# A graph layer on one core: GpSimd takes over h for tiles 1 to 15, chunk 0 in three pieces, the last self term after the main products

## The chip, the cores and the metric

The kernel runs on one core of a Trainium2 chip. The metric is device time in microseconds (us). The kernel before takes 735.01 us, the median of three runs (734.35 to 735.67). The profiled execution took 734.65 us, of which 732.7 us lie between the first and the last instruction in the trace (the span).

## The reference

All in fp32, with 8192 nodes, 128 features and a dense 8192 x 8192 matrix adj:

```python
h = jnp.maximum(_layernorm(x, axis=-1), 0.0)
neigh = adj @ h
W_self, W_neigh = W[:, :128], W[:, 128:]
out = x + h @ W_self.T + neigh @ W_neigh.T + b
```

Nearly all the work is adj @ h.

## The kernel before, in words

**Splitting.** TensorE multiplies in fp32r. To keep fp32 accuracy each operand is split in a high part (rounded by a cast) and a low part (value minus high part), and three products are added up in PSUM: h_hi x a_hi, h_lo x a_hi and h_hi x a_lo. So each piece of adj costs three matmul passes, one cast on ScalarE (L241; a_hi) and one subtraction of two SBUF operands on VectorE (L319; a_lo).

**Tiles and chunks.** h has 64 tiles of 128 rows. adj comes in 256 chunks of 128 x 2048 numbers, 1 MB each, all loaded by SyncE's queue. A chunk feeds 4 banks of 512 columns, 12 matmuls: 4 on L455, 4 on L458, 4 on L464, in this order. In the first 128 chunks two successive chunks belong to one tile of h (ORDER, L25), so chunk 2t is the first that needs tile t. In the second 128 chunks all of h is there already, and strips of 512 output columns are finished one after the other: their sums are projected with W_neigh, and a self term (h transposed, made from x and stored norms) is added.

**Buffers.** Five chunks of raw data (RAW), three of a_hi (HI), two of a_lo (LO). SyncE loads chunk c only when a_lo of chunk c-5 is made (L173). ScalarE's cast of chunk c waits for the load, and for TensorE to be done with chunk c-3 (L240); VectorE's subtraction of chunk c waits for that cast and for TensorE to be done with chunk c-2 (L318).

**Making h.** Tiles are treated in batches (BATCHES, L46): four of four tiles, then six of eight. For a batch VectorE takes means and variances (gather, L331), ScalarE a square root (root, L243), VectorE a reciprocal and four Newton steps (invert, L345), which give a scale and a shift per row. Then, part by part (PARTS, L55), ScalarE makes h = relu(x * scale + shift), one instruction a tile (normal, L248), and casts it to h_hi (L268); VectorE subtracts to h_lo (L369). Parts were 1, 1, 2, 2 and 2 tiles, then 4 each.

**Order.** Each engine runs its own list in the order in which it is written out, and an instruction that waits holds up all behind it on that engine. Loops over chunk numbers place the h work: ScalarE does the h work of a part that begins at tile a behind its cast of chunk 2a-2 (L295), VectorE's low part comes behind the subtraction of chunk 2a-1 (L428). GATHER and INVERT_AT (L47 to L52) say behind which chunk statistics, root and inversion come. TensorE waits for h_hi and h_lo of a part at its first tile (L533 to L536).

**Begin and end.** TensorE first runs 13 matmuls on zeros (L500). Chunks 0 and 1 are split in halves of two banks (split_half, half_lo), so that work begins early. In the last chunks the self term of the last strip (last_self_term, L479, 6 matmuls of 256 columns) stands between chunks 254 and 255 (L556). After chunk 255 ScalarE copies the last sums out in two halves (L308), TensorE projects them (L560), VectorE adds (L447), SyncE stores.

**GpSimd** does nothing in the first 337 us; later it broadcasts a row of norms per strip (L221) and stores strips (L228).

Of the kernel before, what the change touches and what calls it, by code (L numbers as in the profile page):

```python
# [46 lines left out]
GATHER = {1: (4, 6), 2: (6, 8), 6: (8, 10), 10: (10, 12), 14: (12, 14), 17: (14, 16)}  # L47
# [12 lines left out]

HALVED = 2


def count(c):

    return 2 * (c + 1) if c < HALVED else c + 1 + HALVED

# [17 lines left out]
def graph_layer(nc, x, x_t, adj, w_t, bias, norms, out):  # L85
    with ExitStack() as ctx:
# [55 lines left out]
        h_ready = sem("h_ready")  # L142
        h_hi_ready = sem("h_hi_ready")
# [16 lines left out]
        half_ready = sem("half_ready")  # L160

# [3 lines left out]
        def _(sp):  # L165
# [22 lines left out]
            for c in range(CHUNKS):  # L188
# [7 lines left out]
                if c == NORMS_AT:  # L196
                    sp.wait_ge(norm_ready, len(BATCHES))
# [18 lines left out]
        def _(pool):  # L216
# [6 lines left out]

            spread(0)
# [6 lines left out]
        def _(act):  # L231
            def split_half(n):
                half = slice(n % 2 * CHUNK // 2, (n % 2 + 1) * CHUNK // 2)
                act.wait_ge(raw_loaded[n // 2], loads(n // 2))
                nc.scalar.copy(a_hi[:, n // 2, half], raw[:, n // 2, half]).then_inc(hi_ready, 1)  # L235
# [15 lines left out]

            def normalise(k):
                a, b = PARTS[k]
                place = slice(a % AHEAD, a % AHEAD + b - a)
                i = [n for n, (first, last) in enumerate(BATCHES) if first <= a < last][0]
                act.wait_ge(norm_ready, i + 1)
                if b > AHEAD:

                    act.wait_ge(h_lo_ready, sum(last <= b - AHEAD for _, last in PARTS))
                if b - a == 1:  # L260
                    normal(h_hi[:, a, :], a).then_inc(h_hi_ready, 1)
                    normal(h[:, a, :], a).then_inc(h_ready, 1)
                else:
                    for t in range(a, b):
                        mm = normal(h[:, t % AHEAD, :], t)
                    mm.then_inc(h_ready, 1)
                    act.wait_ge(h_ready, k + 1)
                    nc.scalar.copy(h_hi[:, a:b, :], h[:, place, :]).then_inc(h_hi_ready, 1)  # L268
# [37 lines left out]
            act.wait_ge(h_lo_ready, len(PARTS))  # L306
# [5 lines left out]
        def _(dve):  # L312
# [32 lines left out]
            def invert(i):  # L345
# [3 lines left out]
                dve.wait_ge(std_ready, i + 1)  # L349
                nc.vector.reciprocal(y, std[:, a:b]).then_inc(newton_step, 1)  # L350
# [11 lines left out]
            def normalised_lo(k):  # L362
# [89 lines left out]
        def _(pe):  # L452
# [51 lines left out]
            for half in ((0, 1), (2, 3)):  # L504
                pe.wait_ge(hi_ready, half[0] // 2 + 1)
                for n in half:
                    nc.tensor.matmul(psum[n][:], h_hi[:, 0, :], a_hi[:, 0, n * BANK:(n + 1) * BANK],
                                     start=True, stop=False)
                pe.wait_ge(h_lo_ready, 1)
                for n in half:  # L510
                    nc.tensor.matmul(psum[n][:], h_lo[:, 0, :], a_hi[:, 0, n * BANK:(n + 1) * BANK],
                                     start=False, stop=False)
                pe.wait_ge(lo_ready, half[0] // 2 + 1)
                for n in half:
# [4 lines left out]
            pe.wait_ge(hi_ready, 3)
            for n in range(4):  # L520
                if n == 2:
                    pe.wait_ge(hi_ready, 4)
                nc.tensor.matmul(psum[4 + n][:], h_hi[:, 0, :], a_hi[:, 1, n * BANK:(n + 1) * BANK],
                                 start=True, stop=False)
# [5 lines left out]
            for c in range(HALVED, CHUNKS):  # L530
                if c < FIRST:
                    t, e = ORDER[c]
                    for k, (a, _) in enumerate(PARTS):  # L533
                        if e == 0 and t == a:
                            pe.wait_ge(h_hi_ready, k + 1)
                            pe.wait_ge(h_lo_ready, k + 1)  # L536
# [13 lines left out]
                for q in range(GROUPS):  # L550
                    if c == finish_at(q) + 6:
# [3 lines left out]
                        else:  # L555
                            last_self_term()  # L556
# [33 lines left out]
```

## Time and profile before

| | before |
|---|---|
| median of three runs | 735.01 us |
| profiled execution, its time | 734.65 us |
| its span | 732.7 us |
| TensorE busy | 726.3 us (99%), 3185 matmuls |
| VectorE busy | 671.1 us (92%) |
| ScalarE busy | 541.5 us (74%) |
| GpSimd busy | 57.5 us (8%) |
| granted TensorE clock | 1.00 throughout |
| moved by DMA | 281.82 MB, mean 385 GB/s; 415 to 424 GB/s from 5 to 60 us |

A row of the table is the share of the span in which an engine worked on an instruction; busy shares are means over stages, and what a stage is worth is read from the waits in it. Lines (L319) are lines of the kernel before.

### The profile page before, as it was taken

To read this page: it belongs to the slowest core of one execution; us is meant where nothing else is said; L and a number is where in the kernel's file an instruction comes from. 1 tells how busy PE (TensorE), PEld (TensorE's weight loads), DVE (VectorE), ACT (ScalarE), POOL (GpSimd) and SP (SyncE) were. 2 spreads that over 40 slices of the span, in tenths; PEclk is the share of its full clock that TensorE was granted. 3 is DMA by queue.
4 is the path that set the end of the run, shared out by engine and by line. 5 is a ranking of instruction groups with operands and counts; after the bars stand their busy time and mean duration, and the time that the engine had idled before them with its cause. 6 is when DMAs were issued, how large, how long until landed. Compare 5 with 4: busy or idle time off the path is not lost.

```text
span 732.7 us, 8329 instructions
## 1 busy us (share of the span) xinstructions
PE 726.3 (99%) x3185; PEld 597.9 (82%) x3185; DVE 671.1 (92%) x547; ACT 541.5 (74%) x386; POOL 57.5 (8%) x35
## 2 busy tenths in 40 slices
PE   8999999999999999999999999999999999999998
PEld 6778888888888888888888888888888888888886
DVE  7999999999999999998899998999999999999985
ACT  7788777887778788777777666677666776667663
POOL 0000000000000000001020220112202122021200
PEclk9999999999999999999999999999999999999999
DMA  9999999999999999998999999999999999999991
GB/s 372 418 420 420 404 405 414 376 411 413 368 420 388 407 398 392 379 394 323 422 420 391 402 384 393 382 378 410 371 392 385 381 399 378 386 412 380 370 384 47
DMA packets 42919, 281.82 MB, mean 385 GB/s; under 512 B 5280, under 2 KB 5792, under 8 KB 10112
## 3 DMA queue, kind: packets, MB, share of 16 engines
q1 hardware_dynamic: 41680, 277.37, 95.4%
q0 software_dynamic: 1200, 3.93, 1.3%
q8 instruction: 25, 0.41, 0.2%
q14 instruction: 14, 0.11, 0.0%
HBM read 277.02 MB, written 4.26 MB: 384 GB/s over the span
## 4 chain that ended last, share of the span: by engine, by line
PE 96%; DVE 1%; ACT 1%; DMA 1%; issue 0%; SPq 0%; ACTq 0%
PE bank L464 31%; PE bank L455 31%; PE bank L458 31%; DVE a_lo L319 1%; DMA raw<-adj_in 1%; ACT a_hi L235 1%; PE bank L492 0%; PE bank L475 0%; PE bank L494 0%; PE bank L477 0%; PE bank L493 0%; PE bank L476 0%; ACT a_hi L241 0%; DVE a_lo L328 0%; DVE strip_sb L447 0%
## 5 line engine op out<-in xcount | busy, mean ns | idle before, releaser
L319 DVE TENSOR_TENSOR a_lo<-raw,a_hi 128x2048 fp32r<-128x2048 f32 x254 | 584.2, 2314 | 46.3 <-PE bank L464 30.4
L241 ACT CAST a_hi<-raw 128x2048 fp32r<-128x2048 f32 x254 | 484.8, 1916 | 169.4 <-PE bank L464 132.4
L464 PE MATMUL bank<-a_lo,h_hi 128*128 128x512 f32 x1020 | 273.5, 390 | 0.6 <-DVE a_lo L319 0.6
L455 PE MATMUL bank<-a_hi,h_hi 128*128 128x512 f32 x1016 | 271.6, 389 | 0.0
L458 PE MATMUL bank<-a_hi,h_lo 128*128 128x512 f32 x1016 | 271.6, 389 | 0.0
L464 PEld LDWEIGHTS bank<-a_lo,h_hi 128*128 128x128 f32 x1020 | 190.8, 188 | 42.4 <-DVE a_lo L319 3.3
L458 PEld LDWEIGHTS bank<-a_hi,h_lo 128*128 128x128 f32 x1016 | 190.7, 188 | 39.6
L455 PEld LDWEIGHTS bank<-a_hi,h_hi 128*128 128x128 f32 x1016 | 190.7, 188 | 39.6
L221 POOL PARTITION_BROADCAST base<-base x16 | 48.8, 3052 | 448.5 <-DMA base<-norms 337.4
L249 ACT ACTIVATE h<-base,shift,rstd 128x128 f32<-128x128 f32 x64 | 26.6, 484 | 0.0
L228 POOL DMA_DIRECT2D out<-strip_sb x15 | 8.5, 568 | 199.3 <-DVE strip_sb L400 199.3
L333 DVE BATCH_NORM_STATS2 moments<-base 128x6 f32<-128x128 f32 x64 | 17.1, 285 | 2.2 <-DMA base<-x_in 2.2
L337 DVE BATCH_NORM_AGGREGATE mean_var<-moments 128x2 f32<-128x6 f32 x64 | 10.1, 176 | 1.8
L400 DVE SCALAR_TENSOR_TENSOR strip_sb<-bank,bias_col,strip_sb 128x512 f32<-128x512 f32 x15 | 11.2, 745 | 0.0
L369 DVE TENSOR_TENSOR h_lo<-h,h_hi 128x512 fp32r<-128x512 f32 (+2 forms) x19 | 11.1, 587 | 0.0
L387 DVE TENSOR_TENSOR base<-base 128x512 f32<-128x512 f32 x16 | 11.0, 685 | 0.0
L382 DVE TENSOR_TENSOR base<-strip_sb,base 128x512 f32<-128x512 f32 x16 | 11.0, 685 | 0.0
L393 DVE SCALAR_TENSOR_TENSOR ht_lo<-base,ht_hi 128x512 fp32r<-128x512 f32 x16 | 10.9, 679 | 0.0
L268 ACT CAST h_hi<-h 128x512 fp32r<-128x512 f32 (+1 forms) x17 | 9.9, 584 | 0.5
L374 DVE TENSOR_TENSOR n_lo<-bank,n_hi 128x512 fp32r<-128x512 f32 x15 | 10.3, 685 | 0.0
L280 ACT ACTIVATE ht_hi<-base 128x512 fp32r<-128x512 f32 x16 | 10.0, 626 | 0.0
L246 ACT ACTIVATE std<-var_eps 128x8 f32<-128x8 f32 (+1 forms) x10 | 2.1, 206 | 9.1 <-DVE var_eps L343 9.1
(52 smaller groups left out, 108.8 us busy)
## 6 DMA issues: line engine op xcount, KB each, us to landing
raw<-adj_in SPq DMA_DIRECT2D x256, 1024.0 KB, 7.4
strip_sb<-x_t_in SPq DMA_DIRECT2D x16, 256.0 KB, 7.1
out<-strip_sb POOLq DMA_DIRECT2D x15, 256.0 KB, 6.7
base<-x_in SPq DMA_DIRECT2D x6, 512.0 KB, 8.7
base<-x_in SPq DMA_DIRECT2D x4, 256.0 KB, 9.3
base<-norms SPq DMA_DIRECT2D x16, 4.0 KB
out<-strip_sb SPq DMA_DIRECT2D x2, 128.0 KB, 1.8
w<-w_t_in SPq DMA_DIRECT2D x2, 64.0 KB, 6.1
```

The source lines that it names most:

```text
L221: nc.gpsimd.partition_broadcast(rows.rearrange("p n j -> p (n j)"), row[:, q % 2, :, :].rearrange("p n j -> p (n j)")).then_inc(rows_ready, 1)
L241: nc.scalar.copy(a_hi[:, c % HI, :], raw[:, c % RAW, :]).then_inc(hi_ready, 1)
L249: return nc.scalar.activation(place, base[:, t, :], ACT.Relu, bias=shift[:, t:t + 1], scale=rstd[:, t:t + 1])
L319: nc.vector.tensor_tensor(a_lo[:, c % LO, :], raw[:, c % RAW, :], a_hi[:, c % HI, :].bitcast(F32), ALU.subtract).then_inc(lo_ready, 1)
L333: stats = nc.vector.bn_stats(moments[:, t, :], base[:, t, :])
L369: nc.vector.tensor_tensor(h_lo[:, a:b, :], h[:, place, :], h_hi[:, a:b, :].bitcast(F32), ALU.subtract).then_inc(h_lo_ready, 1)
L382: nc.vector.tensor_tensor(scaled, strip_sb[:, q % SLOTS, :], rows[:, 0, :], ALU.mult).then_inc(scaled_ready, 1)
L387: nc.vector.tensor_tensor(scaled, scaled, rows[:, 1, :], ALU.add).then_inc(shifted_ready, 1)
L400: nc.vector.scalar_tensor_tensor(out=slot, in0=work[:], scalar=bias_col[:], in1=slot, op0=ALU.add, op1=ALU.add).then_inc(out_ready, 1)
L455: nc.tensor.matmul(bank[:], h_hi[:, tile, :], a_hi[:, c % HI, n * BANK:(n + 1) * BANK], start=first, stop=False)
L458: nc.tensor.matmul(bank[:], h_lo[:, tile, :], a_hi[:, c % HI, n * BANK:(n + 1) * BANK], start=False, stop=False)
L464: mm = nc.tensor.matmul(bank[:], h_hi[:, tile, :], a_lo[:, c % LO, n * BANK:(n + 1) * BANK], start=False, stop=last)
```

## The change

- The h work of tiles 1 to 15 moves to GpSimd: scaling and shifting (one instruction a tile), the maximum with zero (one a part), and the subtraction that gives h_lo. ScalarE keeps the cast to h_hi, now behind a wait for GpSimd's h. Parts become (0, 1), (1, 4) and fours from there. For tile 0 ScalarE makes h_hi directly, GpSimd makes h, VectorE h_lo.
- The Newton steps of batches 1, 2 and 3 (tiles 4 to 15) move to GpSimd, six small instructions a batch; VectorE keeps the reciprocal. Statistics of tiles 4 to 7 come behind chunks 2 and 3 instead of 1 and 2.
- Chunk 0 is split in pieces of 1, 1 and 2 banks, chunk 1 in two halves as before. For the first bank TensorE runs the product with h_lo last.
- last_self_term comes after chunk 255.

The core of the diff:

```diff
-GATHER = {1: (4, 6), 2: (6, 8), 6: (8, 10), 10: (10, 12), 14: (12, 14), 17: (14, 16)}
+GATHER = {2: (4, 6), 3: (6, 8), 6: (8, 10), 10: (10, 12), 14: (12, 14), 17: (14, 16)}
-INVERT_AT = {i: c + (2 if i < 4 else 1) for i, c in GATHERED.items()}
+INVERT_AT = {i: c + (2 if i in (2, 3) else 1) for i, c in GATHERED.items()}
-PARTS = [(0, 1), (1, 2), (2, 4), (4, 6), (6, 8)] + [(a, a + PER) for a in range(8, TILES, PER)]
+PARTS = [(0, 1), (1, 4)] + [(a, a + PER) for a in range(4, TILES, PER)]
+BY_POOL = 5
+POOL_BATCHES = (1, 2, 3)
+PIECES = [(0, 0, 1), (0, 1, 2), (0, 2, 4), (1, 0, 2), (1, 2, 4)]
...
+            def invert(i):
+                a, b = BATCHES[i]
+                v, y, z = var_eps[:, a:b], guess[:, a:b], scratch[:, a:b]
+                n = 4 * (i - 1)
+                pool.wait_ge(guess_ready, i)
+                nc.gpsimd.tensor_tensor(z, v, y, ALU.mult).then_inc(pool_step, 1)
+                nc.gpsimd.tensor_scalar(shift[:, a:b], mean_var[:, a:b, 0], -1.0, None, ALU.mult)
+                pool.wait_ge(pool_step, n + 1)
+                nc.gpsimd.tensor_tensor(z, z, y, ALU.mult).then_inc(pool_step, 1)
+                pool.wait_ge(pool_step, n + 2)
+                nc.gpsimd.tensor_scalar(z, z, -1.0, 3.0, ALU.mult, ALU.add).then_inc(pool_step, 1)
+                pool.wait_ge(pool_step, n + 3)
+                nc.gpsimd.tensor_tensor(rstd[:, a:b], z, y, ALU.mult).then_inc(pool_step, 1)
+                pool.wait_ge(pool_step, n + 4)
+                nc.gpsimd.tensor_tensor(shift[:, a:b], shift[:, a:b], rstd[:, a:b], ALU.mult).then_inc(pool_norm_ready, 1)
+
+            def normalise(k):
...
+                for t in range(a, b):
+                    mm = nc.gpsimd.tensor_scalar(h[:, t % AHEAD, :], base[:, t, :], rstd[:, t:t + 1], shift[:, t:t + 1],
+                                                 ALU.mult, ALU.add)
+                mm.then_inc(pool_scaled, 1)
+                pool.wait_ge(pool_scaled, k + 1)
+                nc.gpsimd.tensor_scalar(h[:, place, :], h[:, place, :], 0.0, None, ALU.max).then_inc(pool_ready, 1)
+
+            def normalised_lo(k):
...
+                pool.wait_ge(h_hi_ready, k + 1)
+                nc.gpsimd.tensor_tensor(h_lo[:, a:b, :], h[:, place, :], h_hi[:, a:b, :].bitcast(F32),
+                                        ALU.subtract).then_inc(pool_lo_ready, 1)
+
+            normalise(0)
+            normalise(1)
+            normalised_lo(1)
+            for k in range(2, BY_POOL):
+                invert(k - 1)
+                normalise(k)
+                normalised_lo(k)
...
             root(0)
-            split_half(0)
-            normalise(0)
-            split_half(1)
-            split_half(2)
-            normalise(1)
-            split_half(3)
+            split_piece(0)
+            normalise_first()
+            split_piece(1)
+            split_piece(2)
+            split_piece(3)
+            normalise(1)
+            split_piece(4)
...
+                if k < BY_POOL:
+                    act.wait_ge(pool_ready, k + 1)
...
+                if i in POOL_BATCHES:
+                    nc.vector.reciprocal(y, std[:, a:b]).then_inc(guess_ready, 1)
+                    return
...
             invert(0)
-            half_lo(0)
+            piece_lo(0)
             normalised_lo(0)
-            half_lo(1)
-            half_lo(2)
-            normalised_lo(1)
-            half_lo(3)
+            for n in range(1, len(PIECES)):
+                piece_lo(n)
...
-                        else:
-                            last_self_term()
+
+            last_self_term()
```

## Rows read from the trace of the kernel before

**Rows 1.** Waits of TensorE: instruction, releaser, total us, times, longest us.
```profile
PE bank L507 <- ACT h_hi L249: 0.7, 1, 0.7
PE bank L464 <- DVE a_lo L319: 0.6, 2, 0.4
```

**Rows 2.** Timeline of TensorE: start us, us, instruction, count, idle before. Chunks 1, 8, 16, 24, 25.
```profile
13.00 1.07 PE L464 MATMUL bank<-a_lo,h_hi 128*128 128x512 f32 x4
...
30.96 1.07 PE L455 MATMUL bank<-a_hi,h_hi 128*128 128x512 f32 x4
...
53.60 1.08 PE L455 MATMUL bank<-a_hi,h_hi 128*128 128x512 f32 x4
...
75.48 1.07 PE L455 MATMUL bank<-a_hi,h_hi 128*128 128x512 f32 x4
...
78.20 1.07 PE L455 MATMUL bank<-a_hi,h_hi 128*128 128x512 f32 x4
```

**Rows 3.** VectorE's groups, 0 to 60 us: busy us, mean ns, idle before.
```profile
L319 DVE TENSOR_TENSOR a_lo<-raw,a_hi 128x2048 fp32r<-128x2048 f32 x17 | 38.6, 2289 | 2.0 <-ACT a_hi L241 1.9
L328 DVE TENSOR_TENSOR a_lo<-raw,a_hi 128x1024 fp32r<-128x1024 f32 x4 | 4.8, 1225 | 1.2 <-ACT a_hi L235 1.1
L333 DVE BATCH_NORM_STATS2 moments<-base 128x6 f32<-128x128 f32 x16 | 3.7, 282 | 2.2 <-DMA base<-x_in 2.2
L337 DVE BATCH_NORM_AGGREGATE mean_var<-moments 128x2 f32<-128x6 f32 x16 | 1.9, 164 | 0.2
L369 DVE TENSOR_TENSOR h_lo<-h,h_hi 128x512 fp32r<-128x512 f32 x1 | 0.7, 684 | 0.0
L352 DVE TENSOR_TENSOR scratch<-var_eps,guess 128x4 f32<-128x4 f32 x3 | 0.5, 161 | 0.1
```

**Rows 4.** ScalarE's groups, 0 to 60 us, same columns.
```profile
L241 ACT CAST a_hi<-raw 128x2048 fp32r<-128x2048 f32 x18 | 34.2, 1913 | 8.6 <-DMA raw<-adj_in 6.7 <-PE bank L464 1.9
L249 ACT ACTIVATE h<-base,shift,rstd 128x128 f32<-128x128 f32 x12 | 5.2, 485 | 0.0
L268 ACT CAST h_hi<-h 128x512 fp32r<-128x512 f32 x1 | 0.6, 621 | 0.0
```

**Rows 5.** Timeline of GpSimd: a memset, the second and the third broadcast.
```profile
0.25 0.09 POOL L583 MEMSET const-float32-0.0<- 128x1 f32 x1 [0.25 <-issue]
...
366.11 3.20 POOL L221 PARTITION_BROADCAST base<-base  x1 [25.53 <-DVE base L387]
...
388.07 1.30 POOL L221 PARTITION_BROADCAST base<-base  x1 [5.67 <-DVE base L387]
```

**Rows 6.** Timeline of VectorE around these two broadcasts.
```profile
365.86 2.29 DVE L319 TENSOR_TENSOR a_lo<-raw,a_hi 128x2048 fp32r<-128x2048 f32 x1
368.06 3.25 DVE L319 TENSOR_TENSOR a_lo<-raw,a_hi 128x2048 fp32r<-128x2048 f32 x1
...
388.41 2.96 DVE L319 TENSOR_TENSOR a_lo<-raw,a_hi 128x2048 fp32r<-128x2048 f32 x1
```

**Rows 7.** Timeline of ScalarE (casts of chunks 6 and 12) and VectorE (reciprocal, batch 1).
```profile
22.32 1.92 ACT L241 CAST a_hi<-raw 128x2048 fp32r<-128x2048 f32 x1 [1.24 <-DMA raw<-adj_in]
...
39.28 1.91 ACT L241 CAST a_hi<-raw 128x2048 fp32r<-128x2048 f32 x1 [0.70 <-DMA raw<-adj_in]
...
21.11 0.17 DVE L350 RECIPROCAL guess<-std 128x4 f32<-128x4 f32 x1
```

**Rows 8.** Timeline of the end: TensorE and ScalarE.
```profile
724.64 0.28 PE L486 MATMUL bank<-ht_hi,w_hi 128*128 128x256 f32 x1
...
725.36 1.09 PE L455 MATMUL bank<-a_hi,h_hi 128*128 128x512 f32 x4
...
728.30 0.65 ACT L308 COPY h<-bank 128x256 f32<-128x256 f32 x2 [6.93 <-PE bank L464]
...
728.73 1.13 PE L560 MATMUL bank<-h,w 128*128 128x256 f32 x4 [0.46 <-ACT h L308]
```

**Rows 9.** TensorE's groups: the 13 matmuls on zeros.
```profile
L500 PE MATMUL bank<-a_lo 128*128 128x512 f32 x13 | 5.3, 589 | 1.4 <-DVE a_lo L313 1.4
```

More of the change, by code:

```diff
@@ L59 @@
 CONSTS_AT = 60
+PIECES = [(0, 0, 1), (0, 1, 2), (0, 2, 4), (1, 0, 2), (1, 2, 4)]
 HALVED = 2
 def count(c):
-    return 2 * (c + 1) if c < HALVED else c + 1 + HALVED
+    return sum(p[0] <= c for p in PIECES) + max(0, c + 1 - HALVED)
 def loads(c):
@@ L231, in _, with split_piece @@
         def _(act):
[L232 to L235, printed above, removed]
+            def split_piece(n):
+                c, first, last = PIECES[n]
+                piece = slice(first * BANK, last * BANK)
+                act.wait_ge(raw_loaded[c], loads(c))
+                nc.scalar.copy(a_hi[:, c, piece], raw[:, c, piece]).then_inc(hi_ready, 1)
             def split_hi(c):
@@ L254, in normalise @@
                 place = slice(a % AHEAD, a % AHEAD + b - a)
[L255 to L262, printed above, removed]
-                else:
+                if k < BY_POOL:
+                    act.wait_ge(pool_ready, k + 1)
+                else:
+                    i = [n for n, (first, last) in enumerate(BATCHES) if first <= a < last][0]
+                    act.wait_ge(norm_ready, i + 1 - len(POOL_BATCHES))
+                    act.wait_ge(*low_of(k - 2))
                     for t in range(a, b):
@@ L266, in normalise @@
                     mm.then_inc(h_ready, 1)
[L267 to L268 removed]
+                    act.wait_ge(h_ready, k - BY_POOL + 1)
+                nc.scalar.copy(h_hi[:, a:b, :], h[:, place, :]).then_inc(h_hi_ready, 1)
             def bring_sum(q):
@@ L320, in split_lo, with piece_lo @@
                                         ALU.subtract).then_inc(lo_ready, 1)
-            def half_lo(n):
-                c, half = n // 2, slice(n % 2 * CHUNK // 2, (n % 2 + 1) * CHUNK // 2)
+            def piece_lo(n):
+                c, first, last = PIECES[n]
+                piece = slice(first * BANK, last * BANK)
                 dve.wait_ge(hi_ready, n + 1)
-                if n == 2:
+                if c == 1:
                     dve.wait_ge(warmed, 1)
-                nc.vector.tensor_tensor(a_lo[:, c, half], raw[:, c, half], a_hi[:, c, half].bitcast(F32),
+                nc.vector.tensor_tensor(a_lo[:, c, piece], raw[:, c, piece], a_hi[:, c, piece].bitcast(F32),
                                         ALU.subtract).then_inc(lo_ready, 1)
@@ L503, in _ @@
             pe.wait_ge(h_hi_ready, 1)
-            for half in ((0, 1), (2, 3)):
-                pe.wait_ge(hi_ready, half[0] // 2 + 1)
-                for n in half:
+            for p, (_, first, last) in enumerate(PIECES[:3]):
+                pe.wait_ge(hi_ready, p + 1)
+                for n in range(first, last):
                     nc.tensor.matmul(psum[n][:], h_hi[:, 0, :], a_hi[:, 0, n * BANK:(n + 1) * BANK],
                                      start=True, stop=False)
[L509 to L514, printed above, removed]
+                if p:
+                    for n in range(first, last):
+                        nc.tensor.matmul(psum[n][:], h_lo[:, 0, :], a_hi[:, 0, n * BANK:(n + 1) * BANK],
+                                         start=False, stop=False)
+                pe.wait_ge(lo_ready, p + 1)
+                for n in range(first, last):
                     mm = nc.tensor.matmul(psum[n][:], h_hi[:, 0, :], a_lo[:, 0, n * BANK:(n + 1) * BANK],
                                           start=False, stop=False)
+                if not p:
+                    pe.wait_ge(h_lo_ready, 1)
+                    nc.tensor.matmul(psum[0][:], h_lo[:, 0, :], a_hi[:, 0, 0:BANK], start=False, stop=False)
             mm.then_inc(chunk_used, 1)
[L519 to L524, printed above, removed]
+            for p, (_, first, last) in enumerate(PIECES[3:], 3):
+                pe.wait_ge(hi_ready, p + 1)
+                for n in range(first, last):
+                    nc.tensor.matmul(psum[4 + n][:], h_hi[:, 0, :], a_hi[:, 1, n * BANK:(n + 1) * BANK],
+                                     start=True, stop=False)
             for n in range(4):
```

39 lines of the change are left out of this document (32 added, 7 removed).

## The prediction

> **What bounds the kernel now.** I read the busy shares first, then TensorE's waits, its timeline, the groups of VectorE and ScalarE in the first 60 us, last GpSimd's broadcasts. TensorE has hardly any idle time once it runs: two waits for an a_lo, 0.6 us in all, and 0.7 us ahead of the first real product [rows 1]. A chunk costs 12 matmuls; where nothing stalls they follow at 78.20-75.48 = 2.72 us, 0.907 for each of the three products (chunks 24 and 25 [rows 2]). From there TensorE alone sets the pace. So only three things can move the time: when TensorE reaches chunk 24, stalls after it (untouched), and the few us behind the last matmul. Chunks 8, 16 and 24 begin at 30.96, 53.60 and 75.48: 22.64 us from 8 to 16, 0.88 more than 8 x 2.72; 0.12 more from 16 to 24 [rows 2]. VectorE is the tight helper there: a whole a_lo takes 2.29 us of the 2.72 (the next starts 2.20 after it), and statistics of two tiles 0.75 more [rows 3, 6]. ScalarE has room: 1.91 us a chunk [rows 4].
>
> **How GpSimd and VectorE share.** The broadcast at 388.07 took 1.30 us; the one at 366.11, which came 0.25 us after an a_lo had started, took 3.20, and ended 1.15 us after that a_lo's end at 368.15 [rows 5, 6]. The a_lo behind it, due at 368.06, took 3.25 instead of 2.29, and the one at 388.41, under the short broadcast, 2.96 [rows 6]. I read: a GpSimd instruction that comes while an a_lo runs waits for its end, and the next a_lo waits for it. An instruction with one SBUF operand (the statistics) has no such row.
>
> The Trainium skill ("SBUF — State Buffer", section "Who interferes with whom") states this as a lock on a read port that VectorE shares with GpSimd, held for a whole instruction when VectorE reads two SBUF operands and GpSimd reads SBUF. The broadcasts agree (1.30 against 3.20 us); that it holds for GpSimd's arithmetic no run here shows. By it the sum is the one below, without it that of rival A.
>
> **Prices on GpSimd.** No row shows its arithmetic. Between the memset (0.09 us for one column) and the free broadcast (1.30 us for 1024 columns) lies about 1.2 ns a column plus 0.1 [rows 5]. So I take 0.25 for scaling one tile, 0.8 for the maximum over 512 columns with its wait, 1.3 for a subtraction of 512 columns (1024 read), 0.2 for a step on four columns. From below: a step at 0.09. From above: VectorE's 0.16 per small step and ScalarE's 0.49 per tile, which doubles the chain [rows 3, 4].
>
> **Part 1, the start.** The first cast is 512 instead of 1024 columns, a quarter of 1.91 [rows 4], so h_hi and TensorE's first product come some 0.45 us earlier. But ScalarE's list now has a wait for h of tiles 1 to 3 ahead of the second half of chunk 1. GpSimd's list to there: 2 instructions for tile 0, 3 scalings, a maximum. VectorE runs pieces of 0.7, 0.7 and 1.23 us [rows 3], with GpSimd's scalings one by one between them; by this they end at 7.3, 8.9 and 10.35, and the maximum (0.55) gets in behind the third: 10.9. ScalarE's cast of 384 columns (0.5), then the last half (1.0): 12.4. GpSimd's low part (1.0) gets in ahead of VectorE's last piece, which ends at 14.2 (12.1 + 1.0 + 1.1 or so). Chunk 1's third product begins at 14.25, not 13.00 [rows 2]: +1.25. Chunk 2 begins at 15.15. VectorE's a_lo of chunk 2 ends at 16.5, two statistics (0.75), a_lo 3 to 19.5, two more with what closes the batch (0.9), a_lo 4 to 22.65; TensorE wants that at 15.15 + 5.44 + 1.81 = 22.4, 0.25 lost. Chunk 6 begins at 15.15 + 4 x 2.72 + 0.25 = 26.3.
>
> **Part 2, batch 1 (tiles 4 to 7).** Removed from VectorE: four Newton steps (0.8) and two low parts (0.84); from ScalarE: four h tiles, 1.7. Both lay beside TensorE's work. Added: GpSimd's chain of 6 small steps, 4 scalings, a maximum, and ScalarE's wait for it directly behind its cast of chunk 6. Behind that waiting instruction stands the cast of chunk 7, and behind that all of chunk 7.
> The reciprocal comes behind a_lo of chunk 4, at 22.8 (21.11 before [rows 7]). a_lo of chunk 5 holds GpSimd to 25.0; two steps get in, a_lo of chunk 6 runs 25.2 to 27.45; then two statistics (0.75), which leave GpSimd alone, and after them VectorE has nothing, as ScalarE stands since 24.4. Four steps to 28.25, four scalings 29.25, maximum 30.05, cast to h_hi (0.62 [rows 4]) 30.7, cast of chunk 7 32.65. TensorE was due there at 26.3 + 2.72 = 29.0: a stall of 3.65, and 0.5 more for its a_lo (2.29 against the 1.81 of two products). Chunk 8 begins at 26.3 + 5.44 + 4.15 = 35.9 instead of 30.96: **+4.95**. The low part (1.3 on GpSimd) lies beside the cast of chunk 7.
>
> **Part 3, batch 2 (tiles 8 to 11).** From here VectorE's a_lo starts 0.3 us behind the end of the chunk that frees its buffer. With T the end of chunk 10: reciprocal (behind a_lo 12) T+2.75, two steps, a_lo 13 from T+3.1 to 5.4, one step in the gap, a_lo 14 to 8.05, then free: three steps 0.6, scalings 1.0, maximum 0.8 = T+10.45; casts 0.62 and 1.95: T+13.05. Due at T+10.88. ScalarE has stood since T+4.9. Stall 2.2 + 0.5 = 2.7. The removed work also takes away what stalled chunks 8 to 16 before, 0.88 [rows 2]: net **+1.8**.
>
> **Part 4, batch 3 (tiles 12 to 15).** Here three chunks lie between reciprocal and wait instead of two. With T the end of chunk 17: two steps by T+3.1, the others beside statistics of tiles 16 and 17 (5.35 to 6.15), a_lo 21 to 8.45, one scaling, a_lo 22 to 10.95, three scalings and the maximum to 12.5, casts to T+15.1; due T+13.6: 1.5 + 0.5, less the 0.12 of before: **+1.9**.
>
> **Part 5, the end.** The six matmuls of the last self term take 725.36-724.64 = 0.72 us ahead of chunk 255 [rows 8]. Behind it they run while ScalarE copies: copy at 727.58, projection possible at 728.01, TensorE free at 728.11. Gain 0.72-0.10 = **0.62**. If the projection had to wait for all that is behind, the gain would be 0; below 0 nothing, as no work is added.
>
> **Sum.** 4.95 + 1.8 + 1.9 - 0.62 = 8.0 us. On the profiled 734.65 (span 732.7 and 1.95 around it) that is 742.7; this execution lies 0.36 below the median, so 743.0. Loads don't add to it: during a stall the five raw buffers fill up. Bounds: with steps at 0.09 some eight steps a batch save about 0.1 each and scalings and maximum some 0.4, 3.6 in all: 739; with the upper prices 2.2 us a batch more, 749.5.
>
> **The rivals.**
> A. GpSimd's arithmetic does not wait for a_lo, and TensorE ends faster. For it: these are other instructions than the broadcast, and without waits the chain of batch 1 takes 6 x 0.2 + 1.0 + 0.8 = 3.0 us from 21.3, so h is there at 24.3, when ScalarE gets to it (cast from 22.32, 1.92 long [rows 7]). Then ScalarE and VectorE only lose work. What remains is DMA: chunk 12 can't start before its arrival at 39.28 [rows 7] plus cast (1.92) and a_lo (2.29) less 1.81 for two products, about 41.75. Chunk 16 then starts at 52.63 instead of 53.60, 0.97 earlier, and 0.12 goes before chunk 24. 735.01 - 1.1 - 0.62 = 733.3. Against it: the two broadcasts. It decides if the wait per GpSimd instruction is under some 0.3 us.
> B. GpSimd never waits, only a_lo waits for GpSimd (388.41: 2.96 [rows 6]). A batch holds VectorE up for at most 1.0 + 1.0 + 0.7 + 1.3 = 4.0 us, some 3.5 without what falls beside statistics, and saves it 1.6; 1.9 more, 5.7 in three batches. VectorE's idle time ahead of a_lo was 3.2 us in the first 60 [rows 3]; 2.5 are left over, less 0.62 at the end: 736.9. Against it: 3.20 against 1.30 [rows 5].
> C. The forecast, and TensorE's clock falls in the stalls. No row shows that after the first us: the granted clock is 1.00 everywhere. But the 13 first matmuls took 5.3 us, 0.41 each against 0.227 [rows 9]; such a start again costs 13 x 0.18 = 2.4 us after each stall, two of them 748.
>
> The Trainium skill ("TensorE: Matmul & The Clock Gate", Part 1) says the clock goes from 2.4 to 1.2 GHz when TensorE has idled for a while; by it C is possible in the longest stall.
>
> **How the numbers follow.** Forecast 0.60 (743.0; its own range 739 to 749.5), C 0.08, A 0.19, B 0.13. A change under 0.2%, 1.5 us, can't be told from none. Faster than 733.5 is A but for its upper edge, 0.18; within 0.2%, to 736.5, lie that edge and most of B's lower half, 0.10; the rest is slower, 0.72. The range holds A, B, the forecast and C's lower part: 733 to 750.
>
> **What would show it.** In the trace after: GpSimd's steps of 128x4 that seem to last 1 to 2 us when they meet an a_lo, and under 0.3 beside statistics; ScalarE's cast to h_hi of tiles 4 to 7 at about 30 us behind an idle of some 5 us; TensorE waiting for casts of chunks 7, 15 and 23 (about 3.7, 2.2 and 1.5 us); chunk 24 beginning near 84 us. At the end the self term between chunk 255 and L560, with L560 0.1 us behind the copy. It would be wrong if h of tiles 4 to 7 is ready by the end of ScalarE's cast of chunk 6.

## The result, and the profile after

The change takes **754.76 us** (median of four runs, 754.21 to 756.35) against 735.18 in the same comparison: ratio 1.0271, 95% interval 1.0253 to 1.0289. So it is slower by 19.6 us, as forecast in direction, but by two and a half times the 8 us forecast, and beyond the end of the range at 750. The profiled execution has a span of 753.1 us, 20.4 more than before.

TensorE's timeline after the change, with the starts of chunks 2, 6, 7, 8, 15, 16, 23 and 24 (idle time and its releaser in brackets), which answers to [rows 2]:

```profile
19.38 1.07 PE L526 MATMUL bank<-a_hi,h_hi 128*128 128x512 f32 x4
...
30.82 1.07 PE L526 MATMUL bank<-a_hi,h_hi 128*128 128x512 f32 x4
...
38.53 2.08 PE L526 MATMUL bank<-a_hi,h_hi 128*128 128x512 f32 x4 [4.83 <-ACT a_hi L307]
...
43.82 1.13 PE L526 MATMUL bank<-a_hi,h_hi 128*128 128x512 f32 x4
...
66.34 1.20 PE L526 MATMUL bank<-a_hi,h_hi 128*128 128x512 f32 x4 [3.24 <-ACT a_hi L307]
...
70.54 1.38 PE L526 MATMUL bank<-a_hi,h_hi 128*128 128x512 f32 x4
...
92.59 1.20 PE L526 MATMUL bank<-a_hi,h_hi 128*128 128x512 f32 x4 [2.51 <-ACT a_hi L307]
...
95.95 1.08 PE L526 MATMUL bank<-a_hi,h_hi 128*128 128x512 f32 x4
```

Chunk 24 begins 95.95 - 75.48 = 20.47 us later than before; nearly all is lost by then. (In this execution 0.7 us more goes near 370 us, behind a cast of ScalarE that waits 2.04 us for its load. That is why the span grew by 20.4 us although the end gains something, as shown below.) The loss is there in steps: 5.48 at chunk 2 (13.90 before), 12.86 at chunk 8 (30.96), 16.94 at chunk 16 (53.60), 20.47 at chunk 24. TensorE waits exactly where the forecast put the waits, for ScalarE's casts of chunks 7, 15 and 23: 4.83, 3.24 and 2.51 us instead of 3.65, 2.2 and 1.5. New is how long the chunk behind a wait takes: chunk 7 takes 43.82 - 38.53 = 5.29 us, chunk 15 4.20 and chunk 23 3.36, where 2.72 is the pace.

Why ScalarE is late: its waits after the change, 6 to 100 us (instruction, releaser, total us, times, longest).

```profile
ACT h_hi L336 <- POOL h L273: 26.1, 4, 7.4
ACT a_hi L307 <- PE bank L535: 10.3, 11, 2.0
```

Four casts to h_hi wait 26.1 us for GpSimd's maximum. And GpSimd's own timeline (L245 to L254 are the six Newton steps, L269 the scalings, L273 the maximum, L279 the low part), the start and batch 1, with VectorE's a_lo of chunks 5 and 6 in front of the batch:

```profile
9.13 0.44 POOL L269 TENSOR_SCALAR h<-base,rstd,shift 128x128 f32<-128x128 f32 x1 [8.69 <-issue]
9.65 0.57 POOL L273 TENSOR_SCALAR h<-h 128x128 f32<-128x128 f32 x1
10.22 3.96 POOL L269 TENSOR_SCALAR h<-base,rstd,shift 128x128 f32<-128x128 f32 x3
14.27 1.17 POOL L273 TENSOR_SCALAR h<-h 128x384 f32<-128x384 f32 x1
...
27.01 4.46 DVE L388 TENSOR_TENSOR a_lo<-raw,a_hi 128x2048 fp32r<-128x2048 f32 x2
...
27.17 2.16 POOL L245 TENSOR_TENSOR scratch<-var_eps,guess 128x4 f32<-128x4 f32 x1 [10.11 <-DVE guess L421]
29.30 2.26 POOL L246 TENSOR_SCALAR shift<-mean_var 128x4 f32<-128x4 f32 x1
31.53 0.20 POOL L248 TENSOR_TENSOR scratch<-scratch,guess 128x4 f32<-128x4 f32 x1
31.82 0.20 POOL L250 TENSOR_SCALAR scratch<-scratch 128x4 f32<-128x4 f32 x1
...
32.69 1.76 POOL L269 TENSOR_SCALAR h<-base,rstd,shift 128x128 f32<-128x128 f32 x4
34.54 1.49 POOL L273 TENSOR_SCALAR h<-h 128x512 f32<-128x512 f32 x1
36.76 1.26 POOL L279 TENSOR_TENSOR h_lo<-h,h_hi 128x512 fp32r<-128x512 f32 x1 [0.73 <-ACT h_hi L336]
```

Two things are to be seen. A step on four columns takes 0.20 us when VectorE runs statistics or nothing, and 2.16 or 2.26 us when an a_lo runs: those two lie under the a_lo of chunks 5 and 6. And the first scaling starts at 9.13 us, though the shift that it waits for was there at 6.08 and no VectorE instruction with two operands ran after 7.65; the profile calls this idle time "issue", waiting for nothing that it shows.

The granted clock after the change (columns: stretch, its length, busy us and count of PE, PEld, DVE, ACT, POOL, then PEclk, DMA share, GB/s), in the first chunks, chunk 7, chunk 15 and the stretch between:

```profile
10.60:15.20 4.60, 4.52 (x11) 3.59 (x12) 2.99 (x4) 0.00 (x0) 4.51 (x4) 0.50 1.03 423
...
38.50:43.80 5.30, 5.27 (x12) 4.13 (x13) 4.49 (x2) 3.59 (x2) 0.00 (x0) 0.50 0.31 109
43.80:62.90 19.10, 19.10 (x85) 15.62 (x83) 15.22 (x16) 9.69 (x6) 7.66 (x11) 1.00 0.99 386
...
66.30:70.50 4.20, 4.16 (x12) 3.06 (x13) 4.17 (x2) 3.60 (x2) 0.00 (x0) 0.68 0.27 39
```

Before, the clock was 1.00 throughout. Now it is 0.50, that is 1.2 of 2.4 GHz, behind the longest wait, and partly so behind the one ahead of chunk 15; behind the shortest, ahead of chunk 23, it stays at 1.00. So the rival C of the prediction came on top of the forecast.

The end went as forecast. Timeline, answering to [rows 8]:

```profile
747.64 1.07 PE L535 MATMUL bank<-a_lo,h_hi 128*128 128x512 f32 x4
748.55 0.28 PE L557 MATMUL bank<-ht_hi,w_hi 128*128 128x256 f32 x1
...
748.75 0.65 ACT L377 COPY h<-bank 128x256 f32<-128x256 f32 x2 [6.19 <-PE bank L535]
...
749.14 0.28 PE L559 MATMUL bank<-ht_lo,w_hi 128*128 128x256 f32 x1
749.26 1.04 PE L633 MATMUL bank<-h,w 128*128 128x256 f32 x4
```

From the last a_lo product to the projection it is 749.26 - 747.64 = 1.62 us (727.20 to 728.73, 1.53, before): 0.09 more, for 0.72 saved ahead of it: a gain of 0.63 in all.

### The profile page after: what moved, and what is told of

Its sections match the earlier page's. It is cut to its first block, busy times and chain, and to the rows that moved or that the text cites. A ratio compares the mean times of both kernels' runs of the same rounds, so it can differ in the third digit from the quotient of the medians.

```text
span 753.1 us, 8339 instructions
## 1 busy us (share of the span) xinstructions
PE 734.0 (97%) x3185; PEld 602.4 (80%) x3185; DVE 667.4 (89%) x530; ACT 534.6 (71%) x369; POOL 95.0 (13%) x78
## 4 chain that ended last, share of the span: by engine, by line
PE 82%; DVE 6%; POOL 5%; DMA 3%; ACT 2%; issue 2%; SPq 0%; ACTq 0%; DVEq 0%; POOLq 0%
PE bank L535 27%; PE bank L526 26%; PE bank L529 26%; DVE a_lo L388 5%; DMA raw<-adj_in 3%; ACT a_hi L307 2%; POOL h L269 2%; POOL h L273 1%; POOL scratch L248 1%; PE bank L564 0%; PE bank L547 0%; PE bank L563 0%; PE bank L546 0%; PE bank L565 0%; PE bank L548 0%
## 5 line engine op out<-in xcount | busy, mean ns | idle before, releaser
L526 PE MATMUL bank<-a_hi,h_hi 128*128 128x512 f32 x1016 | 273.3, 391 | 10.6 <-ACT a_hi L307 10.6
L526 PEld LDWEIGHTS bank<-a_hi,h_hi 128*128 128x128 f32 x1016 | 191.5, 189 | 52.1 <-ACT a_hi L307 12.2
L336 ACT CAST h_hi<-h 128x512 fp32r<-128x512 f32 (+1 forms) x16 | 9.8, 614 | 26.5 <-POOL h L273 26.1
L315 ACT ACTIVATE h<-base,shift,rstd 128x128 f32<-128x128 f32 x48 | 19.8, 484 | 0.0
L269 POOL TENSOR_SCALAR h<-base,rstd,shift 128x128 f32<-128x128 f32 x16 | 11.8, 750 | 9.0 <-issue 8.7
L455 DVE TENSOR_TENSOR base<-strip_sb,base 128x512 f32<-128x512 f32 x16 | 10.9, 684 | 0.0
L460 DVE TENSOR_TENSOR base<-base 128x512 f32<-128x512 f32 x16 | 10.9, 684 | 0.0
L466 DVE SCALAR_TENSOR_TENSOR ht_lo<-base,ht_hi 128x512 fp32r<-128x512 f32 x16 | 10.9, 679 | 0.0
L442 DVE TENSOR_TENSOR h_lo<-h,h_hi 128x512 fp32r<-128x512 f32 (+1 forms) x13 | 8.2, 634 | 2.7 <-POOL h L273 2.7
```

The lines of the kernel that those rows point to most:

```text
L269: mm = nc.gpsimd.tensor_scalar(h[:, t % AHEAD, :], base[:, t, :], rstd[:, t:t + 1], shift[:, t:t + 1], ALU.mult, ALU.add)
L315: return nc.scalar.activation(place, base[:, t, :], ACT.Relu, bias=shift[:, t:t + 1], scale=rstd[:, t:t + 1])
L455: nc.vector.tensor_tensor(scaled, strip_sb[:, q % SLOTS, :], rows[:, 0, :], ALU.mult).then_inc(scaled_ready, 1)
L460: nc.vector.tensor_tensor(scaled, scaled, rows[:, 1, :], ALU.add).then_inc(shifted_ready, 1)
L526: nc.tensor.matmul(bank[:], h_hi[:, tile, :], a_hi[:, c % HI, n * BANK:(n + 1) * BANK], start=first, stop=False)
```

## The experiments

The times, each beside the kernel before on the same chip:

| run | us | ratio (95%) | chunk 6 | chunk 24 |
|---|---|---|---|---|
| before | 735.18 | | 25.52 | 75.48 |
| the change | 754.76 | 1.0271 (1.0253 to 1.0289) | 30.82 | 95.95 |
| end_only | 734.29 | 0.9991 (0.9982 to 1.0) | 25.65 | 75.29 |
| no_pool | 733.92 | 0.9987 (0.9978 to 0.9996) | 25.71 | 75.55 |
| no_pool_gather | 734.24 | 0.9986 (0.9977 to 0.9994) | 26.23 | 75.93 |
| start_only | 739.99 | 1.0075 (1.0061 to 1.0089) | 31.93 | 80.89 |
| batches_only | 750.26 | 1.0210 (1.0193 to 1.0227) | 26.74 | 90.94 |
| warm | 755.39 | 1.0287 (1.0273 to 1.0301) | 31.88 | 97.25 |
| quiet | 758.46 (one run) | | | |
| filler | 753.83 | 1.0254 (1.0239 to 1.0269) | 33.41 | 95.57 |
| stats_lo | 741.89 (one run) | | 31.29 | 83.08 |
| newton_only | 747.79 | 1.0169 (1.0151 to 1.0187) | 31.47 | 90.09 |
| hlow_only | 751.89 | 1.0233 (1.0215 to 1.0250) | 31.11 | 93.26 |
| early | 749.44 | 1.0187 (1.0171 to 1.0203) | 31.32 | 91.25 |

Chunk starts are those of the profiled execution, one of each kernel.

### Without GpSimd: end_only and no_pool

end_only, on the kernel before:

```diff
                         if q < LAST:
                             self_term(q)
                             project(q)
-                        else:
-                            last_self_term()
+            last_self_term()
```

> The kernel before, with last_self_term behind chunk 255 and nothing else. Theory (the end step of the forecast): 0.62 us faster, 734.5; the last copy starts 0.7 us earlier and L560 waits 0.1 us for the self term. Rival (the end is set by something else, or the matmuls behind the last product hold up its signal): no change or up to 0.1 us slower.

Measured 734.29 against 734.78, 0.5 us less; the interval reaches to 1.0, so the times alone don't settle it. The trace does: from the last a_lo product to the projection it is 1.62 us, as in the change, with the 0.72 us gone ahead of it. The end step stands.

no_pool adds the pieces of chunk 0 and the new order of products, and leaves all h work where it was (cut: TensorE's loop over the pieces):

```diff
+PIECES = [(0, 0, 1), (0, 1, 2), (0, 2, 4), (1, 0, 2), (1, 2, 4)]
...
-            half_lo(0)
+            piece_lo(0)
             normalised_lo(0)
-            half_lo(1)
-            half_lo(2)
+            piece_lo(1)
+            piece_lo(2)
+            piece_lo(3)
             normalised_lo(1)
-            half_lo(3)
+            piece_lo(4)
```

> The change without GpSimd: chunk 0 in pieces of 1, 1 and 2 banks with the product with h_lo last for the first bank, and last_self_term at the end; h, low parts and Newton steps stay where they were before. Theory (all of the loss hangs on GpSimd's work and the waits for it): 734 to 734.6, no slower than end_only, first product about 0.4 us earlier. Rival (the order of pieces and products loses part of it): more than 1 us slower than end_only, seen by chunk 2 at over 14.9 us.

Measured 733.92, a ratio of 0.9987 with its interval just below 1: not slower than end_only. end_only, no_pool and no_pool_gather lie within 0.4 us of each other and can't be told apart. Chunk 24 begins at 75.55, no earlier than before: the pieces themselves show no gain there. So the loss hangs on the move of work to GpSimd, with the waits and the larger parts that came with it.

### Where it splits: start_only and batches_only

```diff
-BY_POOL = 5
-POOL_BATCHES = (1, 2, 3)
+BY_POOL = 2
+POOL_BATCHES = ()
```

> The change with GpSimd's part cut to tiles 0 to 3: h, low parts and Newton steps of tiles 4 to 15 go back to ScalarE and VectorE. Theory (the loss splits at chunk 6: 5.3 us before it, 15.2 us in the batches behind it, 0.6 won at the end): 735.2 + 5.3 - 0.6 = about 740, with chunk 6 at 30.8 and chunk 24 at about 81. Rival (the batches lose because the start has used up all slack, and lose without GpSimd too): over 744.

739.99, as the theory had it. Chunk 6 is 6.41 us late, 1.1 more than expected, and chunk 24 is 5.41 us late: without GpSimd nothing is lost behind chunk 6. From there to chunk 24 it takes 48.96 us, which is 18 x 2.72. So the 1.0 us that the kernel before loses there is gone behind this late start, though no h work of tiles 4 to 15 has moved to GpSimd.

batches_only takes tiles 0 to 3 back to ScalarE and VectorE and leaves the rest of the change (cut: the counts of the waits, which follow from it):

```diff
-            normalise(0)
-            normalise(1)
-            normalised_lo(1)
             for k in range(2, BY_POOL):
                 invert(k - 1)
```

> The complement of start_only: h and low parts of tiles 0 to 3 on ScalarE and VectorE (three tiles in one part), GpSimd keeps tiles 4 to 15 with their Newton steps; its first instruction comes at over 20 us. Theory (the start and the batches cost independently: 5.3 and 15.2 us): 754.8 less 5.3, about 749.5, chunk 2 at 14 to 15 and chunk 6 at 26 to 27. Rival (GpSimd's first arithmetic costs some 8 us whenever it comes): batch 1 is late by several us more than in the change, chunk 8 over 42.

750.26, as expected. The start still costs 1.2 us here (chunk 6 at 26.74; three tiles in one part keep ScalarE from the second half of chunk 1, whose cast begins at 11.81 instead of 10.41). From chunk 6 to 24 it takes 64.20 us against 49.96 before, 14.2 lost (15.2 in the change). GpSimd's first step came at 23.11, right behind the reciprocal, and took 2.15 us, no longer than the a_lo that it met: GpSimd's first arithmetic doesn't cost 8 us at whatever time it comes.

### What GpSimd waits for: stats_lo

In chunks 2 to 24 this kernel leaves the subtraction to a_lo out; VectorE runs one-operand statistics over the same data, 2.4 us a chunk:

```diff
+                if c <= 24:
+                    for n in range(4):
+                        mm = nc.vector.bn_stats(unused[:, 4 * (c - HALVED) + n, :], raw[:, c % RAW, n * BANK:(n + 1) * BANK])
+                    mm.then_inc(lo_ready, 1)
+                    return
                 nc.vector.tensor_tensor(a_lo[:, c % LO, :], raw[:, c % RAW, :], a_hi[:, c % HI, :].bitcast(F32),
```

> The change, but in chunks 2 to 24 a_lo isn't computed: VectorE runs four statistics instructions over the same raw data instead, one SBUF operand each and together about as long (2.4 against 2.29 us). Theory L (GpSimd's steps wait for VectorE's instructions with two SBUF operands): every small step of GpSimd takes 0.2 to 0.3 us, none over 1 us; batch 1 has h 4 us earlier; TensorE's waits ahead of chunks 7, 15 and 23 shrink from 4.8, 3.2 and 2.5 us to under 1 each; chunk 24 at about 82, total about 741. Rival (GpSimd's arithmetic is slow by itself, or any busy VectorE slows it): steps of over 2 us remain, chunk 24 at about 95.

GpSimd's timeline of this run, batch 1 up to h:

```profile
27.63 0.20 POOL L246 TENSOR_TENSOR scratch<-var_eps,guess 128x4 f32<-128x4 f32 x1 [10.62 <-DVE guess L427]
27.80 0.24 POOL L247 TENSOR_SCALAR shift<-mean_var 128x4 f32<-128x4 f32 x1
28.00 0.20 POOL L249 TENSOR_TENSOR scratch<-scratch,guess 128x4 f32<-128x4 f32 x1
...
28.86 0.20 POOL L255 TENSOR_TENSOR shift<-shift,rstd 128x4 f32<-128x4 f32 x1
29.17 1.76 POOL L270 TENSOR_SCALAR h<-base,rstd,shift 128x128 f32<-128x128 f32 x4
31.02 1.49 POOL L274 TENSOR_SCALAR h<-h 128x512 f32<-128x512 f32 x1
```

With VectorE as busy as in the kernel before (55.5 us of those from 20 to 80, 57.3 before), every step takes 0.20 to 0.24 us, in all three batches. From chunk 6 to 24 it takes 51.79 us: 1.8 lost instead of 15.2. So a busy VectorE doesn't hold GpSimd's arithmetic up; a_lo does, for the whole instruction.

The statistics differ from a_lo in more than the second operand: each is shorter and writes hardly anything. A row of the kernel before separates these for a broadcast. The short broadcast of [rows 5], from 388.07 to 389.37, began under another of VectorE's TENSOR_TENSORs, which writes 512 columns but reads only one operand from SBUF (the other is a PSUM bank):

```profile
387.81 0.69 DVE L374 TENSOR_TENSOR n_lo<-bank,n_hi 128x512 fp32r<-128x512 f32 x1
```

The broadcast ended 0.87 us after n_lo, while the one that met an a_lo ended 1.16 us after that a_lo's end: it didn't wait for n_lo. So the second SBUF operand is what is left as the cause; this one row, of a broadcast, is all that tells it from the writing. The Trainium skill ("SBUF — State Buffer", section "Who interferes with whom") states that VectorE's instructions with two SBUF inputs contend with GpSimd's that read SBUF. Both rows agree.

The run also gives the chain's bare length: 27.63 to 32.51, 4.9 us from the first step to h where nothing holds it up.

### Which part of the chain: newton_only and hlow_only

newton_only: `BY_POOL = 2`, GpSimd's loop holds `invert(i)` alone. hlow_only: `POOL_BATCHES = ()`, and `invert(k - 1)` is taken out of the loop.

> The change with h and low parts of tiles 4 to 15 back on ScalarE and VectorE; GpSimd keeps tiles 0 to 3 and the Newton steps of three batches. Theory (each step that meets an a_lo waits for it; the chain is steps, then h): h_hi of batch 1 comes 1.7 us earlier than in the change (1.65 us for h instead of 3.3), so 3.1, 1.5 and no wait ahead of chunks 7, 15, 23; total about 745. Rival (the small steps are cheap, it is h and low parts that cost): like start_only, about 740.

> The change with the Newton steps back on VectorE; GpSimd makes h and low parts of tiles 1 to 15. Theory (each scaling that meets an a_lo waits for it): batch 1's h is ready about 1 us earlier than in the change, some 4 us wait ahead of chunk 7, 2.5 and 1.5 ahead of chunks 15 and 23; total 749 to 751. Rival (the Newton steps alone make the chain too long): about 741.

747.79 and 751.89: 3 and 1 us above what was expected, and both far above start_only. (In newton_only TensorE waits 1.50 us ahead of chunk 23, where no wait was expected.) From chunk 6 to 24 they lose 8.7 and 12.2 us, together more than the 15.2 of the change. The parts don't add up because in each case the chain ends only when VectorE has no a_lo left to run, and it runs out because ScalarE waits: in batch 3, newton_only's last step ends at 82.52, right behind the last a_lo (82.46), and hlow_only's last scaling at 85.82, 0.7 us behind it (85.14). In hlow_only the four scalings, 1.76 us bare, take 5.85 in batch 1 and 7.88 in batch 3 (GpSimd's timeline):

```profile
27.92 5.85 POOL L269 TENSOR_SCALAR h<-base,rstd,shift 128x128 f32<-128x128 f32 x4 [10.93 <-DVE shift L432]
...
77.94 7.88 POOL L269 TENSOR_SCALAR h<-base,rstd,shift 128x128 f32<-128x128 f32 x4 [13.45 <-DVE shift L432]
```

### More room for the chain: early

```diff
-GATHER = {2: (4, 6), 3: (6, 8), 6: (8, 10), 10: (10, 12), 14: (12, 14), 17: (14, 16)}
-INVERT_AT = {i: c + (2 if i in (2, 3) else 1) for i, c in GATHERED.items()}
+GATHER = {1: (4, 6), 2: (6, 8), 7: (8, 10), 8: (10, 12), 13: (12, 14), 14: (14, 16)}
+INVERT_AT = {i: c + 1 for i, c in GATHERED.items()}
```

> The change, with statistics, root and reciprocal of batches 1, 2 and 3 earlier (reciprocal behind chunks 3, 9 and 15 instead of 4, 12 and 19), so that 3, 5 and 7 chunks lie between it and ScalarE's wait instead of 2, 2 and 3; GpSimd does the same work under the same a_lo. Theory (the loss of the batches is the chain of GpSimd's steps, too long for the place of ScalarE's wait): chunk 7 waits about 2 us, 15 and 23 not at all; total 741 to 743. Rival (what GpSimd's locks take from VectorE costs as such): 15 and 23 still wait or a_lo comes late, total over 746.

749.44: the expected total was wrong by 7 us, and the rival's signs came. The waits ahead of chunks 15 and 23 stayed (the chunks begin 2.2 and 1.5 us late), for the chain grew with its room. Batch 3 in this run, behind VectorE's four a_lo's that met its first four steps:

```profile
66.22 9.10 DVE L388 TENSOR_TENSOR a_lo<-raw,a_hi 128x2048 fp32r<-128x2048 f32 x4
...
66.38 2.16 POOL L245 TENSOR_TENSOR scratch<-var_eps,guess 128x4 f32<-128x4 f32 x1 [2.94 <-DVE guess L421]
68.51 2.26 POOL L246 TENSOR_SCALAR shift<-mean_var 128x4 f32<-128x4 f32 x1
70.74 2.21 POOL L248 TENSOR_TENSOR scratch<-scratch,guess 128x4 f32<-128x4 f32 x1
73.03 2.34 POOL L250 TENSOR_SCALAR scratch<-scratch 128x4 f32<-128x4 f32 x1
75.46 0.20 POOL L252 TENSOR_TENSOR rstd<-scratch,guess 128x4 f32<-128x4 f32 x1
75.74 0.20 POOL L254 TENSOR_TENSOR shift<-shift,rstd 128x4 f32<-128x4 f32 x1
76.05 7.76 POOL L269 TENSOR_SCALAR h<-base,rstd,shift 128x128 f32<-128x128 f32 x4
83.89 1.49 POOL L273 TENSOR_SCALAR h<-h 128x512 f32<-128x512 f32 x1
```

It takes from 66.38 to 85.38, 19.0 us, for what takes 4.9 alone: seven a_lo's ran over the eleven instructions, and behind most of them GpSimd got one in. Starting earlier means more a_lo's on the way, not an earlier end: batch 1 began 2.24 us earlier than in the change (24.93 instead of 27.17) and had h 0.25 us earlier (35.78 instead of 36.03). VectorE lost next to nothing by this: the four a_lo's took 9.10 us together, where 2.2 apart makes 8.9. So the rival's cause (what the locks take from VectorE) falls although its signs came; what is lost is lost in ScalarE's list.

### The clock: filler

Matmuls of zeros are added to a running sum ahead of the waits, so that TensorE doesn't idle; ten more stand in chunk 0, and GpSimd makes the zeros by a memset first:

```diff
+FILL = {7: 20, 15: 13, 23: 10}
...
+                if c in FILL:
+                    fill(terms[0][1], FILL[c])
                 pe.wait_ge(hi_ready, count(c))
```

> The change, with matmuls of zeros added to a running sum ahead of the waits: 10 in chunk 0 ahead of the wait for h_lo, 20 ahead of chunk 7, 13 ahead of chunk 15, 10 ahead of chunk 23. They fit in the idle times of 2.5, 4.8, 3.2 and 2.5 us. Theory C (behind the waits TensorE ran at half clock, 0.50 granted from 38.5 to 43.8): chunk 7 takes 2.72 instead of 5.29 us, chunks 15 and 16 together 1.8 less, granted clock 1.0 there, total 4 to 4.5 us less, about 750.5. Rival (these chunks are slow because a_lo and a_hi come late, the clock is only a sign of it): no change, 754.8, or slower by what the added matmuls take.

The windows of chunks 7 and 15 in this run:

```profile
41.10:44.50 3.40, 3.16 (x13) 2.29 (x14) 3.40 (x2) 3.40 (x2) 0.00 (x0) 1.00 0.14 22
...
66.90:73.00 6.10, 5.87 (x24) 4.54 (x25) 6.09 (x3) 5.51 (x3) 0.00 (x0) 1.00 0.52 188
```

The clock stays at 1.00, and chunk 7 takes 3.36 us instead of 5.29 (2.72, and 0.64 for its a_lo, which comes late). Its start is no later: 7.71 us behind that of chunk 6, as in the change. From chunk 6 to 24 it takes 62.16 instead of 65.13 us: the clock's share is 3.0 us. The total is only 0.9 lower, because the start is 2.6 us later in this run: GpSimd's first scaling came at 11.73, though its memset for the zeros had ended at 1.24. The Trainium skill ("TensorE: Matmul & The Clock Gate", Part 1) names idling as the cause of the lower clock. The run with the idle time filled agrees.

### GpSimd's first instruction: warm and quiet

```diff
+            nc.gpsimd.memset(idle[:, 0, :], 0.0).then_inc(idle_ready, 1)
+            pool.wait_ge(idle_ready, 1)
+            nc.gpsimd.tensor_scalar(idle[:, 1, :], idle[:, 0, :], 0.0, None, ALU.max)
             normalise(0)
```

> The change, with a memset and a max over four columns put first in GpSimd's list, on a tile that nothing else uses. Theory W (the first arithmetic instruction of GpSimd costs 3 us once, as it started at 9.13 us and the shift it waits for was there at 6.08): the extra instruction takes that time in the first 4 us, the first scaling starts at about 6.2, chunk 2 some 3 us earlier than 19.38, total about 751.5. Rival (it is the wait itself, or GpSimd's list is fetched late): first scaling still at about 9.1, total 754.8.

quiet is warm with one more line ahead of SyncE's first load:

```diff
+            sp.wait_ge(idle_done, 1)
             load_x(0)
```

> The kernel of the run called warm (a memset and a max over four columns first in GpSimd's list), with all loads held back until that max is done. In warm the max began 9.1 us behind the memset it waits for. Theory D (what GpSimd needs for its first arithmetic comes by DMA and stands behind the loads): with no load under way the max begins within 4 us of the memset. Rival F (a fixed time, or one counted from the program's start): it begins again at 9 to 10 us. The total, with the loads late, says nothing.

GpSimd's timeline in warm, then in quiet:

```profile
0.73 0.10 POOL L284 MEMSET idle<- 128x4 f32 x1 [0.29 <-POOLq L661]
9.94 0.26 POOL L286 TENSOR_SCALAR idle<-idle 128x4 f32<-128x4 f32 x1 [9.11 <-issue]
10.20 0.44 POOL L271 TENSOR_SCALAR h<-base,rstd,shift 128x128 f32<-128x128 f32 x1
```

```profile
0.72 0.10 POOL L286 MEMSET idle<- 128x4 f32 x1 [0.29 <-POOLq L663]
8.12 0.25 POOL L288 TENSOR_SCALAR idle<-idle 128x4 f32<-128x4 f32 x1 [7.30 <-issue]
```

Theories W and D fall (a cost paid once, and something that stands behind the loads). Asking early doesn't help: in warm the instruction was due at 0.83 and started at 9.94; in the change it was due at 6.08 and started at 9.13. And it isn't mainly the loads: with none under way it still started at 8.12, and from 2 to 8 us of quiet the trace has no DMA packet on any queue. So rival F is nearest, a time counted from the program's start, 1 to 2 us shorter without loads. In all runs with arithmetic on GpSimd at the start the first one began between 8.12 and 11.73 us, memsets ran from 0.25 on, and where the first one was due at 23 us (batches_only) it began at once. So in these kernels GpSimd's arithmetic isn't to be had before some 8 to 9 us from the start of the program. What it waits for no row shows; that stays open. So does why filler's came 2 us later still.

### Statistics later, without GpSimd: no_pool_gather

no_pool with the change's `GATHER` and `INVERT_AT`.

> The change without GpSimd (run no_pool), with the statistics of tiles 4 to 7 behind chunks 2 and 3 as the change has them. Theory (VectorE's a_lo of chunks 2 and 3 then come 0.7 us earlier, and the loads leave 0.3 to 0.7 us to win before chunk 12): 733.3 to 733.6, chunk 4 at about 19.6 instead of 20.26. Rival (the loads set the pace there): as no_pool, 733.9.

734.24, chunk 24 at 75.93: no gain over no_pool; chunk 6 begins later (26.23), as the loads allow. The 1.1 us that rival A saw to be won before chunk 24 was not found by any run: no chunk 24 begins more than 0.2 us earlier than before.

## Why the prediction was right and wrong

**Right: what bounds, and the mechanism.** TensorE sets the pace from chunk 24 on; the waits stand at chunks 7, 15 and 23, behind ScalarE's wait for GpSimd's h, and GpSimd waits for a_lo's. The trace shows each link, and stats_lo takes 13.4 of the 15.2 us away with the a_lo's. That the change is a loss at all was read from one pair of rows, 1.30 against 3.20 us for the same broadcast [rows 5].

**Wrong: part 1, the start.** Chunk 6 was put at 26.3 and begins at 30.82, 4.5 us later. The step that failed is the unsaid one that GpSimd begins when the shift is there (6.08); it began at 9.13, 3.05 us later. The other 1.5 us lie in GpSimd's list: from the first scaling to the end of the maximum it took 6.3 us (9.13 to 15.44) where some 4.8 were forecast (to 10.9), 0.6 of it because the maximum over 384 columns took 1.17 us instead of 0.55. The clock fell there too (0.50 from 10.6 to 15.2 us) but cost nothing that lasted: TensorE still waited 0.81 us for ScalarE's cast of the second half of chunk 1. Without GpSimd in the start (batches_only) chunk 6 is 1.2 us late, near the 0.8 forecast.

**Mis-sized: the prices on GpSimd.** A scaling of one tile takes 0.44 us (0.25 assumed), the maximum over 512 columns 1.49 (0.8), a step 0.20 and 0.28 from one to the next (0.2); the subtraction was right (1.26, 1.3 assumed). The bare chain is 4.9 us, not the 3.0 of rival A. The upper prices named in the prediction, ScalarE's 0.49 a tile, were the nearer ones.

**Mis-sized: the clock.** It stood as rival C with 0.08, at 2.4 us for a stall; filler puts it at 3.0 us in all from chunk 6 on. The forecast put the fall at nothing, because no row showed one, but its stall of 3.65 us was longer than any in the trace of before. C's price came from the first 13 matmuls [rows 9], over which the granted clock reads 1.00; that they are slow by the clock is not shown.

**The sum.** From chunk 6 to 24 the change loses 15.2 us where 7.9 were forecast (4.95 less 0.8 at chunk 6, 1.8 and 1.9). Of the 7.3 missing, 3.0 are the clock. Another 3.7 are the three waits: by the chunks' starts less the pace they are 4.99, 3.40 and 2.67 us where 3.65, 2.2 and 1.5 were forecast, 1.2 to 1.3 more each. In batch 1 this is about the price of the scalings and the maximum, 1.76 and 1.49 instead of 1.0 and 0.8; that batches 2 and 3 miss by the same is in keeping with it. The a_lo behind each wait adds 0.64 where 0.5 was put, 0.4 in all, and 0.2 is left. With the start's 4.5 that is the whole 11.8 by which chunk 24 is later than forecast (95.95 against 84.1).

**A wrong reason.** Part 3 took off 0.88 us, and part 4 0.12, because work left ScalarE and VectorE. In start_only that time goes too, behind the late start, though this work hasn't left: the reason isn't needed. The sum didn't suffer by it.

**Right: the end.** 0.62 forecast, 0.63 in the trace; 0.5 in the times of end_only, at the edge of noise.

**The rivals.** A fell with the first step that took 2.16 us under an a_lo. B fell as well: it is GpSimd that waits, and a_lo hardly does (9.10 against 8.9 us for four). C came true in part, in the longer two of three waits, on top of a forecast that was already too low.

## What to carry to other kernels

Work moved from a busy VectorE to GpSimd isn't free help when VectorE's own instructions read two SBUF operands: each instruction of a chain on GpSimd can then cost one of VectorE's, so count instructions, not only columns, and put no in-order wait for the chain on an engine that feeds the bottleneck. (Eleven instructions lasted as long as some four a_lo's in batch 1 of the change, and more than eight in early.) Giving such a chain more room helps little (early: 19 us for a chain of 4.9), and a stall of 2.7 to 4.8 us could cost once more here through TensorE's clock. Before trusting an engine that the trace shows idle at the start, look for a row in which it does that kind of work so early.

## What the runs showed of the hardware that was not expected

- GpSimd's first arithmetic instruction began at 8.12 us without loads and at 9.05 us at the earliest with them, however early it was asked for; memsets run from 0.25 us.
- On GpSimd a maximum with a constant over 128x512 takes 1.49 us, longer than a subtraction of two operands of that size (1.26). On VectorE that subtraction takes 0.68 [rows 3].
- A short GpSimd instruction between two a_lo's costs VectorE almost nothing (4.46 us for two a_lo's with two steps under them, 4.49 without), while the broadcast before had cost one a_lo 0.96 [rows 6].
- After 4.83 us of waiting TensorE ran a whole chunk at a granted clock of 0.50; after 3.24 the mean over a chunk was 0.68. The length of the wait doesn't decide alone: in warm the clock stayed at 1.00 after 3.25 us (chunk 15, 3.36 us long) and fell after 2.70 (chunk 23, mean 0.61, 4.46 us long).
